# Reordering the work of ScalarE, VectorE and TensorE inside a tuned attention block

**Trace summary.** One profiled execution on the slowest core, in us unless ns is written; L12 is line 12 of the kernel. 1 busy time (PEld: TensorE's weight loads), 2 busy tenths in 40 slices (PEclk: granted clock), 3 DMA queues, 4 the chain that ended last, 5 costly groups with the idle time before them and its releaser, 6 DMA issues.

```text
span 1095.3 us, 16543 instructions
## 1 busy us (share of the span) xinstructions
PE 1053.4 (96%) x5426; PEld 872.2 (80%) x5426; DVE 773.5 (71%) x1831; ACT 634.4 (58%) x1301; POOL 520.0 (47%) x506
## 2 busy tenths in 40 slices
PE   6999999999999999999999999999999999999997
PEld 3668878888888878887888878888787878888775
DVE  4668866688558866688657865689657875688576
ACT  5547764477437754477436754477436763577433
POOL 2535653365425653365434643455524652455244
PEclk8999999999999999999999999999999999999999
DMA  6462233132302233132312223023212224022001
GB/s 214 149 218 76 87 97 78 36 100 87 94 13 68 87 97 78 35 101 87 82 25 68 78 84 99 11 94 109 58 58 68 78 78 106 6 96 73 21 20 59
DMA packets 98285, 86.92 MB, mean 79 GB/s; under 512 B 39380, under 2 KB 84052, under 8 KB 98072
## 3 DMA queue, kind: packets, MB, share of 16 engines
q1 hardware_dynamic: 98200, 85.86, 26.4%
HBM read 59.23 MB, written 26.61 MB: 78 GB/s over the span
## 4 chain that ended last, share of the span: by engine, by line
PE 58%; DVE 12%; ACT 9%; DMA 8%; POOL 5%; issue 5%; SPq 2%; POOLq 0%; DVEq 0%; ACTq 0%
PE accumulators L705 16%; PE accumulators L675 14%; PE accumulators L690 11%; PE scores L625 9%; DMA pa_lo<-p_rows 4%; PE transposed L638 4%; DMA p_rows<-turned 3%; DVE p_large L1213 3%; ACT p_large L929 3%; DVE turned L1239 2%; PE scores L894 2%; DVE o_lo L1258 2%; POOL qc L1601 2%; DVE pb_lo L1225 1%; POOL qr L1597 1%
## 5 line engine op out<-in xcount | busy, mean ns | idle before, releaser
L1588 POOL TENSOR_SCALAR p_large<-p_large,rowinv 128x640 f32<-128x640 f32 (+3 forms) x128 | 125.3, 979 | 234.8 <-DVE rowinv L1218 234.8
L937 ACT ACTIVATE pb_hi<-transposed 128x512 fp32r<-128x512 f32 (+3 forms) x256 | 118.1, 509 | 178.6 <-PE transposed L638 178.4
L1597 POOL TENSOR_TENSOR qr<-qr,trig 128x512 f32<-128x512 f32 x80 | 106.2, 1327 | 206.8 <-ACT qr L962 206.8
L929 ACT ACTIVATE p_large<-p_large,negmax 128x640 f32<-128x640 f32 (+3 forms) x128 | 126.4, 988 | 99.3 <-DVE negmax L1213 98.2
L1225 DVE TENSOR_TENSOR pb_lo<-transposed,pb_hi 128x512 fp32r<-128x512 f32 (+3 forms) x256 | 141.8, 585 | 58.7 <-ACT pb_hi L937 58.3
L1213 DVE CUSTOM_DVE_ANT_0 p_large<-scores,mask 128x640 f32<-128x640 f32 (+3 forms) x128 | 130.0, 1016 | 18.4 <-PE scores L625 14.9
L625 PE MATMUL scores<-k_hi,q_hi 128*128 128x512 f32 (+2 forms) x384 | 139.5, 363 | 1.7 <-DVE negmax L1213 1.7
L625 PE MATMUL scores<-k_hi,q_lo 128*128 128x512 f32 (+2 forms) x384 | 131.7, 343 | 0.0
L1588 POOL TENSOR_SCALAR p_small<-p_small,rowinv 128x128 f32<-128x128 f32 (+3 forms) x128 | 97.2, 774 | 71.6 <-DVE rowinv L1218 71.6
L625 PE MATMUL scores<-k_lo,q_hi 128*128 128x512 f32 (+2 forms) x384 | 131.0, 341 | 0.0
L1601 POOL TENSOR_TENSOR qc<-qc,qr 128x512 f32<-128x512 f32 x80 | 116.6, 1458 | 6.5 <-POOL qr L1597 0.3
(11 more groups left out here) (169 smaller groups left out, 2224.4 us busy)
## 6 DMA issues: line engine op xcount, KB each, us to landing
p_rows<-turned SPq DMA_DIRECT2D x31, 640.0 KB, 2.9
pa_lo<-p_rows SPq DMA_DIRECT2D x124, 160.0 KB, 3.2
stage<-in_L_attn_wq_dram SPq DMA_DIRECT2D x32, 256.0 KB, 2.8
stage<-in_L_attn_wo_dram SPq DMA_DIRECT2D x32, 256.0 KB, 3.4
v_rows<-vt SPq DMA_DIRECT2D x32, 128.0 KB, 2.8
v_lo<-v_rows SPq DMA_DIRECT2D x32, 128.0 KB, 3.2
y<-in_L_wmod_dram SPq DMA_DIRECT2D x4, 512.0 KB, 5.6
stage<-in_L_attn_wk_dram SPq DMA_DIRECT2D x8, 256.0 KB, 2.7
```

What stands on the lines that cost most here:

```text
L929: nc.scalar.activation(row(i), row(i), ACT.Exp, bias=negmax[:, i:i + 1], scale=-1.0, accum_out=rowsum[:, i:i + 1]).then_inc(s_exp, 1)
L937: nc.scalar.activation(pt_of(i, part, True), src, ACT.Copy).then_inc(t_hi, 1)
L1588: nc.gpsimd.tensor_scalar(row(i), row(i), rowinv[:, i:i + 1], 1.0, ALU.mult, ALU.mult).then_inc(s_norm, 1)
L1597: nc.gpsimd.tensor_tensor(qr[:, s, :], qr[:, s, :], trig[:, 1, half * HALF:(half + 1) * HALF], ALU.mult).then_inc(r_sin, 1)
```

**Starting point.**

| what | before |
|---|---|
| time, median of 3 | 1097.97 us (1097.91 to 1099.6) |
| profiled execution | 1097.11 us, span 1095.3 us |
| TensorE matmul busy | 1053.4 us, 96% |
| VectorE busy | 773.5 us, 71% |
| ScalarE busy | 634.4 us, 58% |
| GpSimd busy | 520.0 us, 47% |
| granted TensorE clock, mean | 0.991 |

**Computes.**

```python
mod = (silu(c) @ wmod).reshape(1, 6, 1, -1)          # sa, ca, ga, sb, cb, gb
h = layernorm(x) * (1 + ca) + sa
q, k, v = heads(h @ wq), heads(h @ wk), heads(h @ wv)
q, k = q * cos + rotate_half(q) * sin, k * cos + rotate_half(k) * sin
scores = where(causal, q @ k.T / sqrt(128), -inf)    # each k, v serves 4 heads
x = x + ga * (softmax(scores) @ v) @ wo
h = layernorm(x) * (1 + cb) + sb
# per token, one rank r of (8, 16, 32, 64), by argmax of h @ gate_w.T + gate_b
x = x + gb * (h @ W.T + b + (h @ A[:r].T) @ B[:, :r].T)
```

**Modification.** In the first group the columns of the second norm (`second`) come behind a projection of q, and TensorE's wait ahead of them names the bank that they need in place of the product just before. ScalarE and VectorE take the bank of the last projection of place 5 before they split tile 6. In the last head of each group both take k (VectorE also q) before the turned columns (`early_hi`, `early_lo`), and ScalarE does the last exp before them. VectorE turns tile 3 together with tiles 0 to 2, before it masks tile 4 and takes the output's low part. After the last group, the low-rank inputs are loaded into `turned` and no longer into `stage`, so that they wait for no weight split, and TensorE does tile 6's scores before the product with the early keys.

```diff
-        (0, 4): wo(2, 3) + mod("second") + [("q", (1, 0), 0)],
+        (0, 4): wo(2, 3) + [("q", (1, 0), 0)] + mod("second"),
...
-        ag_in = stage[0:AG, 0, :]
-        fb_in = stage[:, 1, 0:KC * MAX_R].rearrange("p (k n) -> p k n", k=KC)
+        ag_in = turned[0:AG, 0:D]
+        fb_in = turned[:, D:D + KC * MAX_R].rearrange("p (k n) -> p k n", k=KC)
...
-            sp.wait_ge(w_lo, w_number(("wo", 3), G7))
-            sp.dma_start(stage[0:MAX_R, 0, :], ffn_a).then_inc(f_low_in, 16)
-            sp.dma_start(stage[MAX_R:AG, 0, :], gate_w).then_inc(f_low_in, 16)
+            sp.dma_start(ag_in[0:MAX_R], ffn_a).then_inc(f_low_in, 16)
+            sp.dma_start(ag_in[MAX_R:AG], gate_w).then_inc(f_low_in, 16)
...
                 if m in ("first", "second"):
-                    pe.wait_ge(a_taken, N.value("a", name, at) - 1)
+                    pe.wait_ge(a_taken, N.value("a", ("mod", "ca" if m == "first" else "cb"), at))
...
             early_transposes(3)
             weight_transposes(1)
+            scores(3, 6, G7)
             weighted(3, 0, G7)
             transposes(3, 4, G7)
-            scores(3, 6, G7)
             weight_transposes(2)
...
# ScalarE, back(h, at)
-                if h:
+                if h in (1, 2):
                     early_hi(h, at)
                 if h == 2:
                     split_hi(("wo", 2), at)
                 exp(h, 7, at)
-                if not h:
+                if last:
+                    fill(h, 5, at, slice(0, 1))
+                if h in (0, 3):
                     early_hi(h, at)
-                fill(h, 5, at, slice(0, -1))
+                fill(h, 5, at, slice(1 if last else 0, None))
                 if last:
                     rotated_hi(("k", 0), at, 1)
                 transposed_hi(h, 6, at)
                 if last:
                     split_hi(("wo", 3), at)
-                fill(h, 5, at, slice(-1, None))
...
# VectorE, front(h, at)
                 hb, ahead = before(h, at)
-                if h or not at.first:
-                    fill(hb, 5, at, slice(-1, None), -ahead)
                 masked(h, 0, at)
...
-                turn(h, at, 0, 1, 2)
+                turn(h, at, 0, 1, 2, 3)
                 if h:
                     masked(h, 4, at)
                 if h or not at.first:
                     output_lo(hb, 1, at, ahead)
                 if not h:
                     masked(h, 4, at)
-                turn(h, at, 3)
...
# VectorE, back(h, at)
-                if h:
+                if h in (1, 2):
                     early_lo(h, at)
                 adds = fillers(h, 5, at.first)[:-1] if not h else []
                 fill(h, 5, at, slice(0, min(1, len(adds))))
                 inverse(h, 7, at)
+                if last:
+                    fill(h, 5, at, slice(0, 2))
                 if h == 2:
                     split_lo(("wo", 2), at)
-                fill(h, 5, at, slice(min(1, len(adds)), -1))
-                if not h:
+                fill(h, 5, at, slice(2 if last else min(1, len(adds)), -1))
+                if h in (0, 3):
                     early_lo(h, at)
                 if last:
                     rotated_lo(("k", 0), at, 1)
+                fill(h, 5, at, slice(-1, None))
                 transposed_lo(h, 6, at)
```

**Outcome.** Faster: a run takes 1.3% less time than it did.

The changed kernel takes 1083.72 us (median of 4 runs, 1083.3 to 1086.4), the kernel before 1098.65 us (also 4 runs): a ratio of 0.9869, 95% interval 0.985 to 0.9887. Repeated later beside three other kernels, the ratio was 0.9879 (0.986 to 0.9898), with 1083.83 us. The profiled execution took 1086.4 us, the slowest of the first four; the others took 1083.3 to 1083.8 us.

A forecast was written before the change was run, and what follows sets the result against it. TensorE, busy nearly the whole span, sets the pace, so only its waits can be won: 9.5 + 3 + 1 + 0.5 - 2, or 12 us less, gives 1086 us, range 1081 to 1093 us.

The forecast's parts named there:

- a late transfer that holds both: ScalarE takes turned columns before last exp and k's swap, so their late transfer delays both; value projection waits 10.8 us.
- most of the value projection's wait of 10.8 us would go: Value projection waiting for k's cosine product, 8 cases: exp and swap going first removes some 9 to 10 us.
- taking the last projection's bank ahead of tile 6's split: Where TensorE just misses a bank, it may remove some tenths per group; 1 us in the sum.
- the earlier columns are worth 3 us: Early-keys product waits 4.0 us for columns; turning tile 3 earlier starts transfers up to 1.4 us sooner, removing about 3.
- GpSimd takes 2 back: Masking tile 4 comes about 0.7 us later and VectorE may wait for GpSimd's tile 3; counted as 2 us more.
- the net term of 1 us: Turning tile 3 early: 3 us gained from earlier columns, less 2 us lost to GpSimd.
- the tail gives 0.5 us: Waits of 1.6 and 1.3 us go, but the output projection starts on VectorE's unchanged weight split; 0.5 us counted.
- The way to the other side: Late tile 3 normalisation delays masking and later splits: half a microsecond in 32 heads, some 16 us, 1102 us; slower 0.05.

**Why the prediction was right.**

The forecast was 1086 us in a range of 1081 to 1093 us, 12 us less than before; measured are 1083.72 us, 14.9 us less. The main cause is the one it named. At the end of each group of heads TensorE stood before the value projection because ScalarE split the turned columns ahead of the last exp and k's swap. With that one order put back in the changed kernel, TensorE waits 7.7 us again in 8 places and the kernel takes 1091.42 us, 7.7 us more (6.5 us by the two ratios to the kernel before).

The forecast's reason for it, a late transfer that holds both, was the smaller part. In the kernel before ScalarE stood idle for the columns in three of the seven groups that have a next one, by 0.62 to 1.10 us, and there TensorE waited 1.77 to 2.23 us. In the other four it did not stand idle, and TensorE waited 1.05 to 1.19 us all the same. One of these (ScalarE, then TensorE):

```profile
144.34 1.28 ACT L943 ACTIVATE pa_hi<-pa_lo 128x1280 fp32r<-128x1280 f32 x1
```

```profile
148.75 1.20 PE L690 MATMUL accumulators<-h_hi,wv_hi 128*128 128x512 f32 x4 [1.05 <-DVE qc L1266]
```

There the split itself, 1.28 us, holds exp and swap.

That 12 us came so near is in part luck. The forecast added up waits alone, and TensorE's idle time in the two profiles fell by 8.1 us, not 12: 7.6 us of waits for tile 6's and other low parts were not foreseen. TensorE's clock, which was not in the sum, gave some 4 us more by an estimate worked out below; what is left, up to 3 us, is not assigned.

**That most of the value projection's wait of 10.8 us would go, 9.5 us.** The wait went as said, and the step was worth nearly that: with this order alone in the kernel before, the ratio was 0.9922, about 8.6 us. But it came about otherwise. 7.1 us of new waits appeared one step on: the next k projection needs the bank of v's second half, whose copy stood behind tile 6's low parts on VectorE. The forecast followed k's bank and not v's. Waits fell by 3.7 us and TensorE's idle time in the profiles by 2.9 us (41.9 to 39.0). The mean granted clock was 0.9903 in 32 executions of the kernel before and 0.9928 in 9 of this one; if that counts in full, it is 0.0025 of 1100 us, nearly 3 us more: an estimate. The rest of the 8.6 us is open.

**That taking the last projection's bank ahead of tile 6's split is worth some tenths per group, 1 us.** This is the term that was mis-sized, and in both directions. With that order alone the kernel before takes 0.32% longer (interval 0.07 to 0.57%), since tile 7's transposes wait 5.1 us for tile 6's low parts. Undone in the changed kernel it costs 6.0 us (1089.7 us; 5.2 us by the ratios): 6.2 us of waits for v's copy and 4.4 us for GpSimd come back, and 5.2 us for low parts go. The parts made one at a time sum to 0.9922 + 0.9944 + 1.0032 + 1.0008 - 3, 0.9906, or 10.3 us less of 1098.65, where all together give 14.4 us by the ratio of 0.9869. Of the three large parts this order alone is worth more beside the others than by itself, so the surplus of some 4 us hangs on it. Which of the others it needs was not tried in pairs, and with intervals of a quarter of a per cent on each ratio the size is rough.

**That the earlier columns are worth 3 us and GpSimd takes 2 back.** In the changed kernel's profile the columns no longer hold any product of TensorE, and TensorE's waits for GpSimd rose from 1.6 to 3.4 us. With the early turning undone, 4.6 us of waits for columns return, 1.7 us of GpSimd's leave, and the kernel takes 4.8 us more (3.7 us by the ratios): the net term of 1 us was too small. Alone in the kernel before it gave 0.56%, for it also shortened the value projection's wait, from 10.8 to 7.4 us.

**That the tail gives 0.5 us.** With the first group's and the tail's parts alone the ratio was 1.0008 (0.9989 to 1.0028). The low-rank inputs are there in time, and TensorE waits 2.2 us for the weight split instead. The forecast had seen that VectorE's order stays, and it was right to credit little.

**The way to the other side, VectorE standing for GpSimd's tile 3 in all heads, at 1102 us.** VectorE does turn tile 3 when GpSimd has just normalised it (GpSimd ends at 503.58, the turning begins at 503.60 in the fourth head of a middle group), but this cost TensorE little: without the new bank order, where it shows most, TensorE's waits for GpSimd are 7.8 us in 30, a quarter of a microsecond each and not a half, and with it 3.4 us.

**What the forecast left out is TensorE's clock.** In the kernel before, it sometimes falls behind the wait ahead of the value projection. Two such projections in the one profile, TensorE in order of time (start, us, instructions, idle time ahead):

```profile
519.92 1.20 PE L690 MATMUL accumulators<-h_hi,wv_hi 128*128 128x512 f32 x4 [2.23 <-DVE qc L1266]
...
644.84 2.07 PE L690 MATMUL accumulators<-h_hi,wv_hi 128*128 128x512 f32 x4 [1.94 <-DVE qc L1266]
```

and the stretches behind them, with the busy time of TensorE, its weight loads, VectorE, ScalarE and GpSimd, then the granted clock, the share of the DMA engines and GB/s:

```profile
519.90:524.50 4.60, 4.58 (x20) 3.82 (x21) 2.22 (x3) 1.10 (x2) 4.52 (x4) 1.00 0.00 2
644.80:646.80 2.00, 1.96 (x5) 1.58 (x6) 0.69 (x1) 0.47 (x1) 1.92 (x2) 0.51 0.00 0
646.80:648.20 1.40, 1.40 (x5) 1.11 (x4) 0.00 (x0) 0.63 (x1) 1.40 (x2) 0.50 0.00 0
```

A granted clock of 0.5 is the lower level, 1.2 GHz, 1.00 the upper, 2.4 GHz. At the upper level the first 12 matmuls of the projection took 522.77 - 519.92 = 2.85 us, and here 649.27 - 644.84 = 4.43 us, so this fall cost 1.6 us. Three profiles have waits of 1.7 us and more there, nine in all (the kernel before, and those with the last projection's bank first and with the first group's and the tail's parts alone): behind five of them, of 1.79 to 2.10 us, the clock fell. In the other eleven profiles, with waits of 1.6 us at most between 72 and 1000 us, it fell nowhere in that stretch. The executions agree, though not every one has a profile. The kernel before had a mean granted clock of 0.9905 in 11 executions, the changed kernel beside it 0.9943 in 6. If the difference counts in full, it is 0.0038 of 1097 us, about 4 us: an estimate, and roughly what two or three falls cost. The changed kernel's profile shows no fall between the first 60 us and the tail. The Trainium skill, "TensorE: Matmul & The Clock Gate", Part 1, says that a hardware monitor sets the clock to one of these two levels by how busy TensorE has been, and that the point at which a kernel's clock first rises varies from run to run. The rows agree on the two levels. That the clock also falls at one wait and not at a like one is what they add: of 2.23 and 1.94 us in one execution, it fell behind the shorter.

**What to carry to other kernels.**

When an engine works through its own order, each instruction holds everything behind it, by its own length and by what it waits for (here 1.27 us, and up to 1.10 us for a transfer); so the first question to a wait of the bottleneck engine is not what released it, but what the releaser did just before. Put the work that the bottleneck needs ahead of the work that waits for memory, and then follow the next consumer of the same bank: an order that costs time by itself (0.3% here) can be worth something beside others (5 to 6 us here). Test such changes both ways, alone and undone, since the parts don't add up, and apply an order only where its wait is: with the last projection's bank taken first in the last head of each group alone, the kernel took 1081.35 us, 2.5 us less than the changed kernel beside it.

**What the runs showed of the hardware.**

One execution of a kernel differs from another largely by its clock. The 11 executions of the kernel before beside the repeated one lay between 1093.67 and 1101.15 us, the one at 1093.67 with a granted clock of 0.994 and the one at 1101.15 with 0.989; the changed kernel, without the waits of about 2 us in the groups, lay within 1.1 us beside it (its first four executions within 3.1 us). Taking out a wait behind which the clock only now and then falls is the likely reason that the kernel became steadier as well as faster. It is not the whole of it: the kernel with tile 3 turned early alone, whose one profile shows no wait over 1.1 us between 72 and 1000 us, still had executions from 1090.64 to 1096.71 us, with granted clocks from 0.994 to 0.988.

That ScalarE does nothing past an instruction that waits is what the late columns' part of the wait rests on. The order of time of the kernel before, first VectorE and then ScalarE, shows it (start, us, instruction, idle time ahead and its releaser):

```profile
513.72 0.08 DVE L1213 DVE_READ_ACCUMULATOR2_ANT negmax<- 128x1 f32 x1
```

```profile
515.52 1.27 ACT L943 ACTIVATE pa_hi<-pa_lo 128x1280 fp32r<-128x1280 f32 x1 [1.10 <-DMA pa_lo<-p_rows]
516.70 1.14 ACT L929 ACTIVATE p_large<-p_large,negmax 128x1024 f32<-128x1024 f32 x1
```

VectorE had the maximum of the last tile at 513.80, and ScalarE stood idle for 1.10 us; its exp came at 516.70, behind the columns. The Trainium skill, "TensorE: Matmul & The Clock Gate", in the part on the array's 32 x 32 sub-arrays, states that ScalarE and VectorE take their queues strictly in order. The trace agrees.

A wait of a busy TensorE that is removed does not always come out of the time in its own size: with the third output weight split behind tile 6, the waits for low parts fell from 7.6 to 2.4 us, those for GpSimd rose from 3.4 to 6.9 us, and the kernel took 1083.24 us, 0.6 us less than the changed kernel beside it.
